# Cross attention with its probabilities transposed by DMAs, values computed a batch ahead, and scores as two products

## The chip, the cores and the metric

The kernel runs on one core of one Trainium2 chip. The metric is the device time in microseconds (us) of one launch; lower is better. Engines are named as in the profile: PE is TensorE (PEld its weight loads), DVE is VectorE, ACT is ScalarE, POOL is GpSimd, SP is SyncE, which here only issues DMAs.

## The reference

One layer in three parts: cross attention, self attention with relative positions, and a low-rank causal attention with a mixture of experts. The change touches the first part alone:

```python
q = split_heads(layernorm(x) @ WQ.T + bq)        # 8 batches of 64 queries, 16 heads of 32
k = split_heads(ctx @ WK.T + bk)                 # 8 batches of 1601 keys, ctx has 512 columns
v = split_heads(ctx @ WV.T + bv)
scores = einsum('bhqd,bhkd->bhqk', q, k) / sqrt(32)
scores = where(mask == 0, 1e-9, scores)
attn = softmax(scores, axis=-1)
out = einsum('bhqk,bhkd->bhqd', attn, v) ...     # then @ WO.T + bo
```

## The kernel before, in words

`cross_attention` (L319 to L730) follows a short stage for the queries and is followed by the output projection and the other two parts, which the change leaves as they are. All products are made of fp16 halves: a number is kept as a high half (rounded by ACT) and a low half (the rest, subtracted by DVE), and a product is three matmuls, low times high, high times low and high times high (`three`, L639).

Per batch the kernel computes the keys in 16 jobs `K` (4 chunks of head dimensions by 4 pieces of 402 keys, each 12 matmuls of 402 columns) and the values in 13 jobs `V` (128 keys each, the last 65; 12 matmuls of 512 columns). Each job fills one of the three PSUM banks of `x_ring`; ACT makes the high half (L444, L449), DVE the low half (L524), and then the bank is free for the job three places later. Two key chunks are held in `kT`, one batch's values in `v`; the first four `V` jobs of a batch run at the end of the batch before it.

The heads are worked in 8 pairs `p`. A pair's scores (`S`, L658) fill 128 rows by 1608 columns in four other PSUM banks. `q_s` holds each head's queries in 128 rows, zero outside the 32 rows of the head. DVE multiplies the scores by the 0/1 mask into `x_prob` (L555), then adds the mask's other term and takes the row maximum (`M`: memset, L563, L567). ACT takes exponentials and row sums (`E`, L453). PE transposes the fp32 probabilities in 13 tiles, in four groups `PT` that go through `x_ring` as jobs too (L710); ACT and DVE split each group into the halves of `x_probT` (L486, L524). After the first group DVE also makes the reciprocal of the row sum (L612, L615). `PV` (L721) multiplies `x_probT` by the values, 39 matmuls of 64 columns; ACT scales the result out of PSUM (`O`, L510). The context is split into halves a batch ahead, in 4 pieces `C` (ACT L114, then POOL for pieces 0 and 1 and DVE for 2 and 3, L122); `Q` and `A` are the next batch's queries and masks.

`batch_steps` writes all of this out as one list of steps, and each engine walks the same list in order, doing its own part of each step:

```python
middle = [("PT", a, 1), ("PV", a, 0), ("PT", a, 2), ("PT", a, 3)]                          # a = p - 1
rest = [("M" + mark, at)] + between + middle[:1] + [("E" + mark, at)] + middle[1:]
return [("S" + mark, at)] + before + [("PT", a, 0)] + rest + after
```

So a pair's exponentials are taken in one iteration and its products with the values follow in the next one. SP issues the loads of the next batch's context, queries and masks (L397, L407 to L417) and the store of a batch's output (L419).

Of the kernel before, what the change touches and what calls it, by code (L numbers as in the profile page):

```python
# [11 lines left out]
F16 = mybir.dt.float16  # L12
# [113 lines left out]
def query_stage(nc, io, keep):  # L126


    with ExitStack() as ctx:
# [24 lines left out]
        with nc.Block() as block:  # L154
# [62 lines left out]
            def _(pe):  # L217
# [32 lines left out]
NG = -(-NKT // 4)  # L250
EARLY = 4
KEYS_AHEAD = [("K", 0, j) for j in range(NC)] + [("K", 1, j) for j in range(NC - 1)]

FIRST_STEPS = (KEYS_AHEAD[:NC] + [("V", 0), ("S", 0), ("V", 1), ("M", 0), ("V", 2), ("E", 0), ("V", 3)]
               + KEYS_AHEAD[NC:])


def pair_steps(p, between, after):


    a = p - 1
    mark, at = ("", p) if p < NP else ("'", 0)
    before = [("PV", a - 1, g) for g in range(1, NG)] + [("O", a - 1)] if a else []

    ahead = {5: [("C", 2)], 6: [("C", 3)], 7: [("Q",)]}.get(p, [])
    middle = [("PT", a, 1), ("PV", a, 0), ("PT", a, 2), ("PT", a, 3)]
    if p == NP:

        rest = between + middle + [("M" + mark, at), ("E" + mark, at)]
    elif ahead:  # L270
        rest = ahead + between + middle[:1] + [("M" + mark, at)] + middle[1:] + [("E" + mark, at)]
    else:
        rest = [("M" + mark, at)] + between + middle[:1] + [("E" + mark, at)] + middle[1:]
    return [("S" + mark, at)] + before + [("PT", a, 0)] + rest + after


def batch_steps(more):


    out = []  # L280
    for p in range(1, NP + 1):
        c = (p + 1) // 2
        between = [("K", c % NK, NC - 1), ("K", (c + 1) % NK, 0)] if p % 2 else [("K", (c + 1) % NK, 1), ("K", (c + 1) % NK, 2)]

        after = {3: [("C", 0)], 4: [("C", 1)], 7: [("A",)]}.get(p, [])
        if p == 1:
            between = [("V", 4), ("V", 5)] + between + [("V", 6), ("V", 7)]
            after = [("V", kt) for kt in range(8, NKT)]
        out += pair_steps(p, between, after)
    p = NP - 1  # L290
    out += [("PV", p, 1), ("V'", 0), ("PV", p, 2), ("V'", 1), ("PV", p, 3), ("O", p), ("V'", 2), ("V'", 3)]
    ahead = ("C", "Q", "A", "S'", "M'", "E'", "V'")
    return [s for s in out if more or not (s[0] in ahead or s in KEYS_AHEAD)]


def jobs(steps):

    return [s for s in steps if s[0] in ("V", "V'", "K", "PT")]
# [1691 lines left out]
```

## Time and profile before

| what | value |
|---|---|
| runs | 1556.56 us median of 3 (1556.1 to 1558.41) |
| the profiled execution | 1552.86 us, its span 1551.1 us |
| PE, PEld, DVE, ACT busy, whole span | 1375.2, 908.6, 1028.8, 768.3 us |
| granted TensorE clock, mean of the span | 0.942 |
| cross attention, from its first key product to the store of the last batch | 32.8 to 940.4 us |

The span is the time from the first to the last instruction. Busy time is the union of an engine's instructions; for matmuls it includes a modelled tail, so the distance between starts, not the mean duration, tells what one costs in a row.

### The profile page before, as it was taken

What the parts mean: (1) busy time and instruction counts of PE and PEld (TensorE: products, weight loads), DVE (VectorE), ACT (ScalarE), POOL (GpSimd) and SP (SyncE); (2) the same over time, 40 slices, a digit from 0 to 9 for tenths busy, and PEclk for the clock granted to TensorE, in tenths of its full rate; (3) what the DMA queues carried; (4) which work ended last, traced back from release to release, by engine and by line L of the source; (5) the groups of instructions that cost most, each with busy time, mean ns of one, the idle gap of its engine ahead of it and who ended that gap; (6) DMA issues with size and microseconds to landing.
All of it is one profiled execution on the core that took longest, in us unless ns stands there. A gap on an engine that the chain in (4) does not pass through costs nothing. (4 is left out here: it accounts for less than half of the span.)

```text
span 1551.1 us, 30685 instructions
## 1 busy us (share of the span) xinstructions
PE 1375.2 (89%) x12426; PEld 908.6 (59%) x12426; DVE 1028.8 (66%) x1613; ACT 768.3 (50%) x1134; POOL 113.9 (7%) x53
## 2 busy tenths in 40 slices
PE   6999998999998998999999985895946679999995
PEld 3456556566465465565565563464724477888884
DVE  4558568468478377487487482534466788999982
ACT  3346346346355355265364352620113467888882
POOL 0001000000010010010010000000100101111210
PEclk9999999999999999999999997995578779999998
DMA  7300300300300300300300005097011459999991
GB/s 240 101 1 23 94 1 23 93 23 1 93 22 1 93 23 1 93 23 5 89 23 5 1 1 217 0 217 137 1 34 51 181 206 345 367 369 366 372 327 41
DMA packets 93280, 166.89 MB, mean 108 GB/s; under 512 B 16720, under 2 KB 51152, under 8 KB 93008
## 3 DMA queue, kind: packets, MB, share of 16 engines
q1 hardware_dynamic: 90304, 157.32, 30.4%
q0 software_dynamic: 2848, 7.60, 2.6%
q8 instruction: 111, 1.82, 0.5%
q14 instruction: 17, 0.14, 0.0%
HBM read 149.18 MB, written 16.78 MB: 107 GB/s over the span
## 5 line engine op out<-in xcount | busy, mean ns | idle before, releaser
L642 PE MATMUL x_ring<-wv_s,ctx_s 128*128 128x512 f16 (+1 forms) x1248 | 276.6, 379 | 2.2 <-DVE x_probT L524 2.2
L642 PE MATMUL x_ring<-ctx_s,wk_s 128*128 128x402 f16 x1536 | 271.6, 333 | 4.0 <-DVE ctx_s L122 2.4
L1477 DVE SCALAR_TENSOR_TENSOR e_w<-e_raw,e_w 128x2048 f16<-128x2048 f32 x90 | 204.3, 2287 | 27.8 <-ACT e_w L1473 27.8
L642 PEld LDWEIGHTS x_ring<-ctx_s,wk_s 128*128 128x128 f16 x1536 | 150.0, 98 | 109.6 <-DVE ctx_s L122 2.8
L642 PEld LDWEIGHTS x_ring<-wv_s,ctx_s 128*128 128x128 f16 (+1 forms) x1248 | 121.4, 99 | 140.2 <-DVE x_probT L524 3.7
L524 DVE SCALAR_TENSOR_TENSOR x_probT<-x_ring,x_probT 128x512 f16<-128x512 f32 (+1 forms) x256 | 144.3, 585 | 57.9 <-ACT x_probT L486 57.1
L524 DVE SCALAR_TENSOR_TENSOR x_v<-x_ring,x_v 128x512 f16<-128x512 f32 (+1 forms) x104 | 71.9, 691 | 164.2 <-ACT x_v L449 164.2
L1473 ACT ACTIVATE e_w<-e_raw 128x2048 f16<-128x2048 f32 x90 | 169.4, 1902 | 0.0
L1685 PE MATMUL e_ps<-e_outT,e_w 128*128 128x128 f16 x2880 | 165.4, 220 | 2.6 <-DVE e_w L1477 1.4
L1685 PEld LDWEIGHTS e_ps<-e_outT,e_w 128*128 128x128 f16 x2880 | 163.3, 99 | 3.3 <-DVE e_w L1477 1.6
L710 PE MATMUL x_ring<-const,x_prob 128*128 128x128 f32 (+1 forms) x832 | 139.4, 284 | 24.8 <-ACT x_prob L453 15.3
L449 ACT ACTIVATE x_v<-x_ring 128x512 f16<-128x512 f32 (+1 forms) x104 | 61.9, 595 | 180.0 <-PE x_ring L642 180.0
L444 ACT ACTIVATE x_kT<-x_ring,bias_k 128x402 f16<-128x402 f32 x128 | 75.9, 593 | 145.4 <-PE x_ring L642 145.4
L642 PE MATMUL x_ps_s<-x_kT,x_q_s 128*128 128x402 f16 x768 | 141.5, 333 | 0.5 <-DVE x_kT L524 0.3
L486 ACT ACTIVATE x_probT<-x_ring 128x512 f16<-128x512 f32 (+1 forms) x256 | 123.9, 512 | 35.3 <-PE x_ring L710 34.5
L453 ACT ACTIVATE x_prob<-x_prob,x_negmax 128x1608 f32<-128x1608 f32 x64 | 104.7, 1635 | 62.1 <-DVE x_negmax L567 62.0
L555 DVE TENSOR_TENSOR x_prob<-x_ps_s,x_mask 128x1608 f32<-128x1608 f32 x64 | 116.8, 1825 | 16.0 <-PE x_ps_s L642 15.0
L710 PEld LDWEIGHTS x_ring<-const,x_prob 128*128 128x128 f32 (+1 forms) x832 | 95.8, 142 | 49.6 <-DVE x_kT L524 19.8
L563 DVE CUSTOM_DVE_ANT_0 x_prob<-x_prob,x_mask_add 128x1608 f32<-128x1608 f32 x64 | 124.1, 1939 | 0.0
L642 PE MATMUL x_ps_o<-x_v,x_probT 128*128 128x64 f16 (+1 forms) x2496 | 102.9, 194 | 17.3 <-DVE x_probT L524 17.3
L642 PEld LDWEIGHTS x_ps_o<-x_v,x_probT 128*128 128x128 f16 (+1 forms) x2496 | 94.6, 98 | 35.2 <-DVE x_probT L524 22.4
L524 DVE SCALAR_TENSOR_TENSOR x_kT<-x_ring,bias_k,x_kT 128x402 f16<-128x402 f32 x128 | 80.4, 634 | 52.4 <-ACT x_kT L444 51.4
(251 smaller groups left out, 1389.8 us busy)
## 6 DMA issues: line engine op xcount, KB each, us to landing
e_raw<-in_w SPq DMA_DIRECT2D x90, 1024.0 KB, 7.2
ctx_raw<-in_ctxT SPq DMA_DIRECT2D x32, 804.0 KB, 6.6
x_mask_raw<-in_mask SPq DMA_DIRECT2D x16, 400.2 KB, 9.4
scratch_k_rel<-p_x SPq DMA_DIRECT2D x8, 256.0 KB, 3.3
scratch_k_rel<-p_attnT SPq DMA_DIRECT2D x8, 256.0 KB, 4.8
scratch_q_rel<-p_x SPq DMA_DIRECT2D x8, 256.0 KB, 5.7
scratch_q_rel<-p_attnT SPq DMA_DIRECT2D x8, 256.0 KB, 4.5
k_rel<-scratch_k_rel POOLq DMA_DIRECT2D x2, 1024.0 KB, 14.3
```

The costliest lines, as they stand in the source:

```text
L444: nc.scalar.activation(kT[:, c % 2, 0, j * KC:(j + 1) * KC], bank[:, 0:KC], ACT.Identity, bias=bias_k[:, c:c + 1]).then_inc(job_hi, 1)
L449: nc.scalar.activation(v[0:n, 0, kt, :], bank[0:n, :], ACT.Copy, scale=V_SCALE / W_SCALE).then_inc(job_hi, 1)
L453: nc.scalar.activation(prob[:, p % 2, :], prob[:, p % 2, :], ACT.Exp, bias=negmax[:, p % 2:p % 2 + 1], scale=SCALE / W_SCALE, accum_out=to ...
L486: nc.scalar.activation(probT[0:n, 0, 4 * g:4 * g + len(group(g)), :], bank[0:n, 0:w].rearrange("p (a c) -> p a c", c=P), ACT.Copy, scale=P ...
L524: return nc.vector.scalar_tensor_tensor(out=out, in0=psum, scalar=scale, in1=hi, op0=op, op1=ALU.subtract)
L555: nc.vector.tensor_tensor(prob[:, p % 2, :].rearrange("p (c n) -> p c n", n=KC), ps_s[:, :, 0:KC], mask01[:].rearrange("p (c n) -> p c n", ...
L563: nc.vector.tensor_tensor_reduce(out=prob[:, k, :], in0=prob[:, k, :], in1=mask_add[:], scale=1.0, scalar=LOWEST, op0=ALU.add, op1=ALU.max ...
L642: last = nc.tensor.matmul(out, a(i), b(j), start=(start and n == 0), stop=(stop and n == 2))
L710: last = nc.tensor.transpose(bank[0:n, a * P:(a + 1) * P], prob[:, p % 2, kt * P:kt * P + n], ident)
L1473: self.nc.scalar.activation(self.part(n, 0), self.raw[:, n % RAW], ACT.Copy, scale=W_SCALE).then_inc(self.w_hi, 1)
L1477: self.nc.vector.scalar_tensor_tensor(out=self.part(n, 1), in0=self.raw[:, n % RAW], scalar=W_SCALE, in1=self.part(n, 0), op0=ALU.mult, op ...
L1685: last = nc.tensor.matmul(to, a(i), b(j), start=(start and n == 0), stop=(stop and n == 2))
```

## The change

Four edits, all in cross attention.

1. The order of work. `pair_steps` and `batch_steps` are replaced by `iteration`: each of a batch's 8 iterations is `S(p)`, one job, `L(p-1)`, `M(p)`, a second job, `PV(p-2)`, `E(p)`, `H(p)`, the other jobs, `O(p-2)`. Eight `V` jobs and six `K` jobs of the next batch now run in the last three iterations, and `v` is held twice. The loop over batches takes two batches a round; SP's part is written out for all 8.
2. Transposing. The groups `PT` go. ACT makes the high half of the probabilities before they are transposed (`H`, one instruction of 128 x 1608) and DVE the low half (`L`, one of 128 x 1608), both in SBUF. SP issues a transposing DMA for each half of each pair, 128 x 1664 fp16 into 13 tiles of 128 x 128. `PV(p)` waits for both.
3. Scores. `kT` now holds, for each of the two head pairs of a chunk, the high halves of its 64 rows on those rows and the low halves of the same on the other 64. High queries times this stack gives two of the three products at once, so a pair's scores take 8 matmuls (4 of them of 64 rows) where they took 12. The high and low halves of a `K` job are each made by two instructions of 64 rows, and the high halves of the queries by 8 instructions of 64 rows.
4. SP's order. The transposes share SP's queue with the loads. A batch's three first context pieces, queries and masks are issued at its start; the last context piece is issued in the fifth iteration behind the transposes of pairs 3 and 4; the store of the batch before goes out in the second iteration.

```diff
+def iteration(p, jobs, early=(), middle=(), lag=2):
+    low = [("L", p - 1)] if p >= 1 or lag == 2 else []
+    product, read = ([("PV", p - 2)], [("O", p - 2)]) if p >= 2 or lag == 2 else ([], [])
+    return ([("S", p), jobs[0]] + list(early) + low + [("M", p), jobs[1]] + product + list(middle)
+            + [("E", p), ("H", p)] + list(jobs[2:]) + read)
...
+        out = (iteration(0, mixed(keys_of(1, 2, 3), values_of(8, 9, 10)))
+               + iteration(1, mixed(keys_of(2, 0, 1), values_of(11, 12)))
+               + iteration(2, keys_of(2, 2, 3)))
+    out += iteration(3, keys_of(3, 0, 1), middle=[("C", 0)]) + iteration(4, keys_of(3, 2, 3), middle=[("C", 1)])
+    out += iteration(5, keys_of(0, 0, 1, mark="'") + values_of(0, 1, mark="'"), middle=[("C", 2), ("C", 3)])
+    out += iteration(6, mixed(keys_of(0, 2, 3, mark="'"), values_of(2, 3, 4, mark="'")))
+    out += iteration(7, mixed(keys_of(1, 0, 1, mark="'"), values_of(5, 6, 7, mark="'")), early=[("Q",)], middle=[("A",)])
+    if not more:
+        out = [s for s in out if s[0] not in ("C", "Q", "A", "K'", "V'")]
+        out += [("L", NP - 1), ("PV", NP - 2), ("O", NP - 2), ("PV", NP - 1), ("O", NP - 1)]
...
-        v = sb("v", [P, 2, NKT, D], F16)
+        v = sb("v", [P, 2, 2, NKT, D], F16)
-        probT = sb("probT", [P, 2, NKT, P], F16)
+        prob_s = sb("prob_s", [P, 2, 2, NKT * P], F16)
+        probT = sb("probT", [P, 2, 2, NKT, P], F16)
...
+                def turn(a, p, part):
+                    n, k = a.pair(p), p % 2
+                    sp.wait_ge((p_hi, p_lo)[part], n + 1)
+                    if part == 0 and not (a.first and p < 2):
+                        sp.wait_ge(o_done, n - 1)
+                    sp.dma_start_transpose(probT[:, k, part], prob_s[:, k, part]).then_inc(
+                        turned[part][k], 16)
...
+                    for p in range(NP):
+                        if p or not a.first:
+                            turn(a, p - 1, 1)
+                        turn(a, p, 0)
+                        if p == 1 and not a.first:
+                            store(a)
+                        if p == 4:
...
+                            if a.more:
+                                sp.wait_ge(ctx_ready[0], b + 2)
+                                load_context(sp, io, keep, b + 1, NC - 1, 0)
...
                 def keys(bank, c, j):
-                    nc.scalar.activation(kT[:, c % 2, 0, j * KC:(j + 1) * KC], bank[:, 0:KC], ACT.Identity,
-                                         bias=bias_k[:, c:c + 1]).then_inc(job_hi, 1)
+                    for u in range(2):
+                        rows = slice(u * 64, u * 64 + 64)
+                        last = nc.scalar.activation(kT[rows, c % 2, u, j * KC:(j + 1) * KC], bank[rows, 0:KC], ACT.Identity,
+                                                    bias=bias_k[rows, c:c + 1])
+                    last.then_inc(job_hi, 1)
...
+                def high(a, p):
+                    n, k = a.pair(p), p % 2
+                    act.wait_ge(exp_done, n + 1)
...
+                    nc.scalar.activation(prob_s[:, k, 0, 0:KPAD], prob[:, k, :], ACT.Copy, scale=P_SCALE).then_inc(p_hi, 1)
...
+                    for u in range(2):
+                        rows, other = (slice(w * 64, w * 64 + 64) for w in (u, 1 - u))
+                        last = low(kT[other, c % 2, u, cols], bank[rows, 0:KC], kT[rows, c % 2, u, cols], bias_k[rows, c:c + 1])
+                    last.then_inc(job_lo, 1)
...
+                def low_halves(a, p):
...
+                    dve.wait_ge(p_hi, n + 1)
...
+                    low(prob_s[:, k, 1, 0:KPAD], prob[:, k, :], prob_s[:, k, 0, 0:KPAD], P_SCALE).then_inc(p_lo, 1)
...
+                    for j in range(NC):
+                        rows = slice(p % 2 * 64, p % 2 * 64 + 64)
+                        keys_j = kT[:, p // 2 % 2, p % 2, j * KC:(j + 1) * KC]
+                        nc.tensor.matmul(ps_s[:, j, 0:KC], q_s[rows, 1, 2 * p:2 * p + 2, :].rearrange("p h s -> p (h s)"),
+                                         keys_j[rows], start=True, stop=False)
+                        last = nc.tensor.matmul(ps_s[:, j, 0:KC], q_s[:, 0, 2 * p:2 * p + 2, :].rearrange("p h s -> p (h s)"),
+                                                keys_j, start=False, stop=True)
...
+                def outputs(a, p):
...
+                    for part in range(2):
+                        pe.wait_ge(turned[part][k], 16 * (NP // 2 * a.b + p // 2 + 1))
```

## Rows read from the trace of the kernel before

**Rows 1.** Busy times by stretch: cross attention, one batch (length; PE, PEld, DVE, ACT, POOL; PEclk, DMA).
```profile
32.80:940.40 907.60, 859.72 (x6880) 521.84 (x6880) 599.70 (x1001) 446.25 (x806) 43.83 (x14) 1.00 0.13 37
400.05:512.60 112.55, 107.29 (x862) 65.00 (x861) 75.33 (x125) 56.32 (x102) 6.25 (x2) 1.00 0.14 40
```

**Rows 2.** Timeline: unbroken runs of PE's instructions, one for each kind.
```profile
418.93 13.12 PE L642 MATMUL x_ring<-wv_s,ctx_s 128*128 128x512 f16 x60 [0.28 <-DVE x_probT L524]
...
443.00 1.05 PE L642 MATMUL x_ps_o<-x_v,x_probT 128*128 128x64 f16 x27
...
444.36 4.24 PE L642 MATMUL x_ring<-ctx_s,wk_s 128*128 128x402 f16 x24
...
450.12 2.21 PE L642 MATMUL x_ps_s<-x_kT,x_q_s 128*128 128x402 f16 x12
...
920.02 1.06 PE L710 MATMUL x_ring<-const,x_prob 128*128 128x128 f32 x8 [0.70 <-ACT x_prob L453]
```

**Rows 3.** Timeline: two mask products in a row, one pair with two key jobs.
```profile
443.50 1.82 DVE L555 TENSOR_TENSOR x_prob<-x_ps_s,x_mask 128x1608 f32<-128x1608 f32 x1
...
452.66 1.82 DVE L555 TENSOR_TENSOR x_prob<-x_ps_s,x_mask 128x1608 f32<-128x1608 f32 x1
```

**Rows 4.** Groups of the batch 400.05 to 512.60: DVE's and ACT's instructions (count, busy, mean ns, idle before).
```profile
L524 DVE SCALAR_TENSOR_TENSOR x_probT<-x_ring,x_probT 128x512 f16<-128x512 f32 x24 | 16.5, 687 | 6.6 <-ACT x_probT L486 6.5
...
L563 DVE CUSTOM_DVE_ANT_0 x_prob<-x_prob,x_mask_add 128x1608 f32<-128x1608 f32 x8 | 15.6, 1954 | 0.0
...
L486 ACT ACTIVATE x_probT<-x_ring 128x512 f16<-128x512 f32 x24 | 14.3, 594 | 3.9 <-PE x_ring L710 3.8
...
L444 ACT ACTIVATE x_kT<-x_ring,bias_k 128x402 f16<-128x402 f32 x16 | 9.5, 593 | 17.9 <-PE x_ring L642 17.9
...
L114 ACT ACTIVATE ctx_s<-ctx_raw 128x1608 f16<-128x1608 f32 x4 | 6.2, 1545 | 0.1
L510 ACT ACTIVATE x_out_b<-x_ps_o,x_rtotal 64x32 f32<-64x32 f32 x16 | 4.5, 280 | 4.1 <-PE x_ps_o L642 3.9
L122 DVE TENSOR_TENSOR ctx_s<-ctx_raw,ctx_s 128x1608 f16<-128x1608 f32 x2 | 3.7, 1834 | 1.2 <-ACT ctx_s L114 1.2
...
L440 ACT ACTIVATE x_q_s<-x_q_raw,const 128x256 f16<-128x256 f32 x4 | 1.7, 496 | 0.0
```

**Rows 5.** Timeline: what follows what on DVE and ACT within a pair.
```profile
436.86 0.14 DVE L612 TENSOR_SCALAR x_rtotal<-x_total 128x1 f32<-128x1 f32 x1
...
439.18 0.64 DVE L524 SCALAR_TENSOR_TENSOR x_kT<-x_ring,bias_k,x_kT 128x402 f16<-128x402 f32 x1
...
449.61 1.64 ACT L453 ACTIVATE x_prob<-x_prob,x_negmax 128x1608 f32<-128x1608 f32 x1
...
451.23 0.75 ACT L486 ACTIVATE x_probT<-x_ring 128x512 f16<-128x512 f32 x2
...
458.47 1.18 DVE L524 SCALAR_TENSOR_TENSOR x_kT<-x_ring,bias_k,x_kT 128x402 f16<-128x402 f32 x2
```

**Rows 6.** DMA: 1055 to 1063 us (packets), one context piece alone at 119.5 us (us to landing).
```profile
DMA packets 5028, 1.28 MB, mean 160 GB/s; under 512 B 5028, under 2 KB 5028, under 8 KB 5028
...
ctx_raw<-in_ctxT SPq DMA_DIRECT2D x1, 804.0 KB, 4.4
```

**Rows 7.** Timeline: POOL's subtraction and the row maximum beside it.
```profile
453.49 3.13 POOL L122 TENSOR_TENSOR ctx_s<-ctx_raw,ctx_s 128x1608 f16<-128x1608 f32 x1 [100.06 <-ACT ctx_s L114]
...
455.49 2.83 DVE L563 CUSTOM_DVE_ANT_0 x_prob<-x_prob,x_mask_add 128x1608 f32<-128x1608 f32 x1
```

**Rows 8.** Timeline: PE's first scores and SP's last store (start, length, engine, instruction).
```profile
46.61 2.21 PE L642 MATMUL x_ps_s<-x_kT,x_q_s 128*128 128x402 f16 x12 [0.31 <-DVE x_kT L524]
...
940.43 0.52 SPq L423 DMA_DIRECT2D scratch_attn<-x_out_b  x1
```

**Rows 9.** Busy times by stretch, end of the last batch (columns as in rows 1).
```profile
917.00:932.00 15.00, 9.48 (x134) 7.31 (x132) 13.37 (x26) 8.41 (x17) 0.00 (x0) 0.97 0.01 1
932.20:934.60 2.40, 2.06 (x20) 1.93 (x21) 0.14 (x1) 1.63 (x4) 0.00 (x0) 0.50 0.00 0
```

More of the change, by code:

```diff
@@ new lines, in keys_of, with values_of, mixed, batch_steps @@
+def keys_of(c, *pieces, mark=""):
+    return [("K" + mark, c, j) for j in pieces]
+def values_of(*tiles, mark=""):
+    return [("V" + mark, kt) for kt in tiles]
+def mixed(keys, values):
+    return [keys[0], values[0], keys[1]] + values[1:]
+def batch_steps(first, more):
+    if first:
+        out = (keys_of(0, 0) + [("C0", NC - 1)] + keys_of(0, 1) + [("Q0",), ("A0",)] + keys_of(0, 2, 3)
+               + iteration(0, keys_of(1, 0) + values_of(0) + keys_of(1, 1) + values_of(1) + keys_of(1, 2, 3) + values_of(2, 3), lag=0)
+               + iteration(1, values_of(4, 5) + keys_of(2, 0, 1) + values_of(6, 7, 8, 9, 10, 11, 12), lag=0)
+               + iteration(2, keys_of(2, 2, 3), lag=0))
+    else:
+        out = (iteration(0, mixed(keys_of(1, 2, 3), values_of(8, 9, 10)))
[8 more added lines that the diff above has]
+        out += [("L", NP - 1), ("PV", NP - 2), ("O", NP - 2), ("PV", NP - 1), ("O", NP - 1)]
+    return out
@@ L426, in cross_attention @@
+                for b in range(B):
+                    body(Batch(b, b % 2, first=b == 0, more=b < B - 1))
             POOL_PIECES = (0, 1)
@@ L515, in _, with low @@
-                batches(act, first, body)
+                            exponentials(a, s[1])
+                        elif s[0] == "H":
+                            high(a, s[1])
+                        elif s[0] == "O":
+                            outputs(a, s[1])
+                batches(act, body)
             @block.vector
             def _(dve):
-                def low(out, psum, hi, scale=None):
-                    if scale is None:
-                        return nc.vector.tensor_tensor(out, psum, hi, ALU.subtract)
+                def low(out, psum, hi, scale):
@@ new lines, in outputs @@
+                def outputs(a, p):
+                    n, k, h = a.pair(p), p % 2, p % NP
+                    if p == 0:
+                        pe.wait_ge(job_lo, a.done(("V", NKT - 1)))
+                    for part in range(2):
+                        pe.wait_ge(turned[part][k], 16 * (NP // 2 * a.b + p // 2 + 1))
+                    if not (a.first and p == 0):
+                        pe.wait_ge(o_read, 2 * n)
+                    for kt in range(NKT):
+                        m = tile_keys(kt)
+                        last = three(ps_o[:, k * 64:k * 64 + 64], lambda i: probT[0:m, k, i, kt, :],
+                                     lambda i: v[0:m, a.half(p), i, kt, h * 64:(h + 1) * 64], kt == 0, kt == NKT - 1)
+                    last.then_inc(o_done, 1)
@@ new lines, in body @@
+                def body(a):
+                    n = 0
+                    for s in a.steps:
+                        if s in a.jobs:
+                            if a.first and n < NC:
+                                pe.wait_ge(ctx_ready[n], 1)
+                            user = bank_user(0 if a.first else 1, n)
+                            if user is not None:
+                                pe.wait_ge(job_lo, a.before(n) - user + 1)
+                            bank = a.bank(n)
+                            n += 1
+                        if s[0] in ("K", "K'"):
+                            if s[0] == "K'" and s[1] == 0:
+                                pe.wait_ge(ctx_ready[s[2]], a.b + 2)
```

444 lines of the change are left out of this document (184 added, 260 removed).

## Prediction

> **What bounds the kernel now.** I read the busy times by stretch first. Cross attention takes 907.6 of 1551.1 us, and one batch of its loop 112.5 us, of which PE is busy 107.3, DVE 75.3 and ACT 56.3, at full clock [rows 1]. The reader is to see that PE is the bound and that 5 us of a batch are its waits. All the change's work is in this stretch; the rest of the span is taken as it is.
>
> What PE's work costs I took from unbroken runs in the timeline, since mean durations overlap [rows 2]. 24 matmuls of 402 columns take 4.24 us with a tail of some 0.16, so 0.170 each and 2.04 for a K job; 60 of 512 columns take 13.12, so 0.216 each and 2.59 for a V job; 12 score matmuls cost 2.04 with their tail off; 8 transposes take 1.06 with a tail near 0.2, so 0.11 each; 27 products with the values take 1.05, so 0.037 each. A pair with two K jobs is then 2.04 (scores) + 4.08 (two K) + 13 x 0.11 (PT) + 39 x 0.037 (PV) = 9.0 us, and two such mask products lie 9.16 apart [rows 3]. The price list holds.
>
> **What PE loses.** 104 transposes a batch, 11.5 us, and 32 score matmuls, 5.4 us. What stays per batch is 16 x 2.04 + 13 x 2.59 + 8 x 1.36 + 8 x 1.44 = 88.7 us. The 64-row matmuls I cost like the full ones: they stream the same 402 columns. If PE stayed the bound, a batch would gain 19 to 23 us.
>
> **What DVE and ACT get.** From DVE go the low halves of 32 groups, 18 us (24 of 687 ns and 8 short ones); it gets 8 `L`, whose nearest row is the context's subtraction, 1834 ns at the same shape [rows 4], 14.7 us. A K job's low half becomes two instructions of the same 402 columns; two in a row take 1.18 us where one takes 0.64 [rows 5], 9 us a batch. DVE's 75 become about 81 us. ACT loses 24 of 594 ns and 8 short ones and gets 8 `H` (the context's high half has their shape, 1545 ns), a second high half for each K job and 4 more for the queries [rows 4]: 56 become about 63. By busy time PE would still lead, 88.7 to 81 to 63.
>
> **The step that decides.** Every engine walks one list in order, so I followed a pair around it. Before `M(p)` DVE must do `L(p-1)`, which waits for ACT's `H(p-1)`; but ahead of `L(p-1)` stands the iteration's first job, whose high half ACT makes only after `H(p-1)` and `O`. So there is a ring: `O` 0.58 (two of 280 ns), K high 1.08 (two of 593 ns, the second 0.48 behind the first, as in the 0.75 us that a long and a short one take), K low 1.18, `L` 1.83, reciprocal and `M` 2.32 (436.86 to 439.18), `E` 1.73 (449.61 to 451.23 and its accumulator's read), `H` 1.54 [rows 4, 5]: 10.3, with six handovers 10.4 us. None of it overlaps itself. A pair with two K jobs took 9.16 and will take 10.4, though PE's work in it falls to 6.9. Iterations 2, 3 and 4 are such.
>
> Walking the others in the same way, from `M` to `M`:
> - 0 to 1, 14.6: PE (S, 3 V, 2 K and PV are 14.65).
> - 1 to 2, 13.4: ring, two more high halves, a wait for scores.
> - 2 to 5, 31.2: the ring three times.
> - 5 to 6, 15.0: ring, two V high halves 1.2, and 3 for the last context piece. Its load now stands in SP's queue behind pair 4's transpose and takes 4.4 us [rows 6]; it was there long before. Behind ACT's wait for it stand `E(5)` and `H(5)`.
> - 6 to 7, 16.7: ring, K and two V high halves 2.3, queries 8 x 0.4 and DVE's last of them.
> - 7 to 0, 14.3: PE.
>
> That is 105.2. POOL's subtractions now fall on the ring: beside one, a row maximum took 2.83 in place of 1.83 [rows 7]. Two a batch make between 0 and 2 us; I take 1.3, between. **A batch takes 106.5 in place of 112.5.**
>
> **The transposing DMA** has no row. One moves 128 x 1664 x 2 bytes. Lower bound: 1664 pieces of 256 bytes at the rate of a stretch in which all packets were of that size, 5028 in 8 us [rows 6]: 2.65 us. Upper bound: at the same rate, in pieces of 32 bytes (16 rows of one column), 13312 of them: 21 us. I take the lower, because a source row is 3328 bytes and a tile's row 256, and 5 us to landing (a piece of 804 KB takes 4.4). Then two take 5.3 of a ring of 10.4. PV comes a whole iteration after `L`, and where it still waits, some 3 us in iterations 3 to 5, PE has that to spare: its slack of 3.5 us in a short pair is the cover, and without it a batch would pay 9 us. The transpose of pair 7's low half stands behind the next batch's first loads, 3.3 MB or at most 18 us at 4.4 a piece; it is wanted 22 us after them, so nothing. SP's store moves up and waits for nothing late. Values a batch ahead remove no wait by themselves (PE is full there now); they even out the jobs, which the walk has.
>
> **The ends.** First scores start at 46.6 as now [rows 8]. PE's iterations 0 and 1 of the first batch take 19.9 and 28.8 (it has 14 jobs more), `M(2)` ends at 104; 31.2 + 15 + 16.7 + 14.3 and POOL's share bring the second batch's `M(0)` to 182.5. Six batches of 106.5 end at 822. In the last, 14.6 + 13.4 + 20.8 lead to `M(4)`; then no jobs are left and the ring is `L`, reciprocal, `M`, `E`, `H`, 7.5 us, three times: `M(7)` at 893. `E` and `H` 3.3, `L` 1.8, transpose 5, PV and `O` 2.1: the store goes out at 905.5 where it was at 940.4 [rows 8]. **Minus 35 us**: 1552.9 becomes 1518 for the profiled execution, which lies 3.7 under the median of the runs; 1522 by the median. I say 1520.
>
> **Rivals.** (1) *The ring is looser and PE or DVE the bound*: `L`, `H` or the 64-row halves quicker than their nearest rows. The larger of PE and DVE, summed per iteration, gives 95 us a batch, 17.5 less than before: with the ends some 6 x 11.5 + 10 under my 1520, 1440. For it: PE's removed 17 us are certain. Against: the order of the list. Chance 0.18.
>
> (2) *The transposes become the bound*, slower than before. Place: SP's queue, 16 of them a batch. They decide when 16 T exceeds 112.5, T = 7.0 us; over 5.2 they already stretch the short pairs. At 21 us a batch takes 339 and the launch 1557 + 8 x 227 = 3370. For it: nothing in this trace moves columns, and small packets are its slowest. Against: long rows on both sides. Chance 0.20.
> The Trainium skill has a rule that speaks for it (VectorE: DVE Perf Modes, "The three transpose paths"): 1309 ns for a 128 x 128 transpose by DMA, 390 by TensorE. If the 13 tiles went one after another a DMA would take 17 us, an estimate, and a batch 272. No run here shows the DMA; PE's 0.11 us per tile in a row [rows 2] is far below the page's 390, so its figures are of single ones.
>
> (3) *PE's clock falls in its new waits.* With PE busy 63% it held 0.97; right behind, after waits, it stood at 0.50 [rows 9], the lower of its two levels, 1.2 GHz. PE would be busy 83% but stand some 3.5 us at a time in iterations 3 to 6. Were iteration 6 then run at the lower level, its 14.65 us of work would cost up to 7 more a batch: 1575. It decides from 4.5 us a batch. Chance 0.10, a third of it still faster.
>
> (4) *It does not do what it says*: the doubled halves and the ring eat the whole gain, 1554 to 1560. Chance 0.04.
>
> **How the numbers follow.** My forecast, bound by the ring at 103 to 110 us a batch (1485 to 1550), gets 0.48. 0.2%, 3 us, is what a measurement of this kernel can tell from no change. Faster: 0.48 + 0.18 + 0.03, taken 0.68; same 0.04; slower 0.28. The range 1425 to 1590 takes in the forecast, (1), (3), (4) and the mildest of (2), and leaves out nearly 0.2.
>
> **What would show it.** Right: mask products 10 to 11 us apart in iterations 2 to 4; PE busy 83% of a batch and DVE 78%; `H` near 1.5 and `L` near 1.8 us; transposes landing in 3 to 6 us; ACT waiting for the last context piece. Wrong: transposes 7 us apart or more while DVE and ACT idle (2); mask products 8.5 apart (1); a clock under 0.95 in the loop (3); a batch outside 103 to 110.

## The result, and the profile after

The changed kernel takes 1606.94 us (median of 4 runs, 1605.32 to 1607.87); the kernel before took 1556.33 beside it. The ratio is 1.0322, with a 95% interval of 1.0304 to 1.0340. The forecast was 1520 and faster, the range ended at 1590: sign and range are both wrong. The profiled execution's span is 1603.2 us, 52 more than before; cross attention now lasts from 34.8 to the last store at 992.62, where it lasted from 32.8 to 940.43 [rows 8]. The loss lies in this stage.

First the busy times by stretch: the stage, one batch of the loop, and two neighbouring stretches of that batch (columns as in [rows 1]).

```profile
34.80:992.60 957.80, 812.52 (x5792) 411.68 (x5792) 698.37 (x938) 529.65 (x774) 46.25 (x14) 0.92 0.44 92
309.13:423.69 114.56, 100.39 (x720) 50.89 (x719) 88.24 (x118) 66.66 (x98) 6.61 (x2) 0.93 0.45 99
347.00:357.70 10.70, 9.38 (x82) 5.14 (x82) 8.40 (x14) 7.75 (x10) 0.54 (x1) 1.00 0.43 81
357.70:371.00 13.30, 7.66 (x63) 4.24 (x61) 11.09 (x15) 7.74 (x10) 3.38 (x2) 0.80 0.34 64
```

Against [rows 1]: a batch has 142 recorded matmuls fewer (136 by the list), yet PE is busy 100.4 us of 114.6 where it was busy 107.3 of 112.5, and its clock is 0.93 where it was 1.00. DVE rose from 75 to 88, ACT from 56 to 67. No engine is full: the order of the work is the bound. The two last lines are two short iterations, cut at the row maxima. By the list PE has the same 71 matmuls in each; the cuts put 82 into the first and 63 into the second. One lasts 10.7 us, the next 13.3, and POOL's column tells them apart.

The ring that the forecast walked stands in the timeline of the first of these. It starts at the row maximum at 347.01 (L614) and ends at the next one, at 357.73.

```profile
347.01 1.83 DVE L614 CUSTOM_DVE_ANT_0 x_prob<-x_prob,x_mask_add 128x1608 f32<-128x1608 f32 x1
...
349.07 1.64 ACT L510 ACTIVATE x_prob<-x_prob,x_negmax 128x1608 f32<-128x1608 f32 x1 [3.45 <-DVE x_negmax L618]
...
350.91 1.54 ACT L520 ACTIVATE x_prob_s<-x_prob 128x1608 f16<-128x1608 f32 x1
352.48 0.59 ACT L529 ACTIVATE x_out_b<-x_ps_o,x_rtotal 64x32 f32<-64x32 f32 x2
353.10 2.42 ACT L497 ACTIVATE x_kT<-x_ring,bias_k 64x402 f16<-64x402 f32 x4
...
353.13 1.31 PE L678 MATMUL x_ps_o<-x_v,x_probT 128*128 128x64 f16 x39 [1.32 <-ACT x_out_b L529]
354.33 1.29 DVE L569 SCALAR_TENSOR_TENSOR x_kT<-x_ring,bias_k,x_kT 64x402 f16<-64x402 f32 x2 [2.11 <-ACT x_kT L497]
...
355.64 1.83 DVE L569 SCALAR_TENSOR_TENSOR x_prob_s<-x_prob,x_prob_s 128x1608 f16<-128x1608 f32 x1
...
357.16 3.31 POOL L122 TENSOR_TENSOR ctx_s<-ctx_raw,ctx_s 128x1608 f16<-128x1608 f32 x1 [97.85 <-ACT ctx_s L114]
...
357.73 4.43 DVE L614 CUSTOM_DVE_ANT_0 x_prob<-x_prob,x_mask_add 128x1608 f32<-128x1608 f32 x1
```

Each step starts where the one before ends, on alternating engines: `M` 2.06, `E` 1.84, `H` 1.57, `O` 0.62, K high 1.23 (two of the four at 353.10), K low 1.31, `L` 1.75, reciprocal 0.34: 10.72 us. The idle times in brackets say the same from the other side: ACT stood 3.45 us for DVE's maximum, DVE 2.11 for ACT's halves, PE 1.32 for ACT's `O`. The last line is what the forecast priced too low: beside POOL's subtraction the maximum takes 4.43 us in place of 1.83. It does so twice in each of seven batches; the source view counts 64 maxima of median 1834 and longest 4428 ns.

Two more places, the scores' matmuls and the DMAs (here the page's line of the queue, with its packets, MB and share of the span, then two kinds of issue in the batch 309 to 424, with KB and median us to landing):

```profile
323.33 0.34 PE L704 MATMUL x_ps_s<-x_kT,x_q_s 64*128 64x402 f16 x1
323.60 0.34 PE L706 MATMUL x_ps_s<-x_kT,x_q_s 128*128 128x402 f16 x1
323.88 0.34 PE L704 MATMUL x_ps_s<-x_kT,x_q_s 64*128 64x402 f16 x1
```
```profile
q1 hardware_dynamic: 307392, 211.87, 48.3%
```
```profile
ctx_raw<-in_ctxT SPq DMA_DIRECT2D x5, 804.0 KB, 6.4
...
x_probT<-x_prob_s SPq DMA_TRANSPOSE x17, 3.8
```

A 64-row and a 128-row matmul in turn start 0.275 us apart, where equal ones of as many columns start 0.170 apart [rows 2]: 8 take 2.2 us where 12 took 2.04. A transpose lands in 3.8 us.

Lastly ACT in iteration 7, and the step from one batch to the next. The PE and DVE lines at 305.21 and 311.41 are from one such step, those at 419.57 and 431.06 from the next; the last line is from the step after two more batches.

```profile
408.74 1.19 ACT L497 ACTIVATE x_kT<-x_ring,bias_k 64x402 f16<-64x402 f32 x2 [2.03 <-PE x_ring L678]
409.96 4.17 ACT L489 ACTIVATE x_q_s<-x_q_raw,const 64x256 f16<-64x256 f32 x8
```
```profile
305.21 2.76 PE L678 MATMUL x_ring<-wv_s,ctx_s 128*128 128x512 f16 x12 [2.51 <-DVE x_v L569]
...
311.41 1.82 DVE L604 TENSOR_TENSOR x_prob<-x_ps_s,x_mask 128x1608 f32<-128x1608 f32 x1
...
419.57 4.45 PE L678 MATMUL x_ring<-wv_s,ctx_s 128*128 128x512 f16 x12 [2.51 <-DVE x_v L569]
...
431.06 1.83 DVE L604 TENSOR_TENSOR x_prob<-x_ps_s,x_mask 128x1608 f32<-128x1608 f32 x1 [5.20 <-issue]
...
666.02 1.83 DVE L604 TENSOR_TENSOR x_prob<-x_ps_s,x_mask 128x1608 f32<-128x1608 f32 x1 [3.57 <-issue]
```

**Distances of the row maxima**, the mean over the six batch-to-batch steps from 201.86 to 903.94, beside the forecast (which had them 105.2 in all and 1.3 for POOL beside them):

| iterations | measured | forecast |
|---|---|---|
| 0 to 1 | 15.0 | 14.6 |
| 1 to 2 | 15.4 (14.7 where the clock stayed up, up to 16.7) | 13.4 |
| 2 to 3 | 10.7 | 10.4 |
| 3 to 4, 4 to 5 | 13.2, 13.3 (each with a long maximum, 2.6) | 10.4, 10.4 |
| 5 to 6 | 14.25 | 15.0 |
| 6 to 7 | 18.2 | 16.7 |
| 7 to 0 | 16.8 (14.8 to 19.65) | 14.3 |
| a batch | 117.0 | 106.5 |

### The profile page after: what moved, and what is told of

The parts are those of the page before. It is cut to its first block and busy times, and to the rows that moved or that the text cites. A ratio compares the mean times of both kernels' runs of the same rounds, so it can differ in the third digit from the quotient of the medians.

```text
span 1603.2 us, 27649 instructions
## 1 busy us (share of the span) xinstructions
PE 1329.8 (83%) x11338; PEld 798.9 (50%) x11338; DVE 1127.5 (70%) x1550; ACT 851.6 (53%) x1102; POOL 116.3 (7%) x53
## 5 line engine op out<-in xcount | busy, mean ns | idle before, releaser
L678 PE MATMUL x_ring<-ctx_s,wk_s 128*128 128x402 f16 x1536 | 298.5, 351 | 27.0 <-DVE x_kT L569 15.2
L569 DVE SCALAR_TENSOR_TENSOR x_kT<-x_ring,bias_k,x_kT 64x402 f16<-64x402 f32 x256 | 162.7, 636 | 186.1 <-ACT x_kT L497 182.8
L497 ACT ACTIVATE x_kT<-x_ring,bias_k 64x402 f16<-64x402 f32 x256 | 150.7, 589 | 100.1 <-PE x_ring L678 97.1
L614 DVE CUSTOM_DVE_ANT_0 x_prob<-x_prob,x_mask_add 128x1608 f32<-128x1608 f32 x64 | 153.6, 2400 | 0.0
L569 DVE SCALAR_TENSOR_TENSOR x_prob_s<-x_prob,x_prob_s 128x1608 f16<-128x1608 f32 x64 | 117.3, 1833 | 5.4 <-ACT x_prob_s L520 3.6
L122 POOL TENSOR_TENSOR ctx_s<-ctx_raw,ctx_s 128x1608 f16<-128x1608 f32 x14 | 46.3, 3304 | 798.0 <-ACT ctx_s L114 798.0
L520 ACT ACTIVATE x_prob_s<-x_prob 128x1608 f16<-128x1608 f32 x64 | 98.8, 1543 | 4.0
L704 PE MATMUL x_ps_s<-x_kT,x_q_s 64*128 64x402 f16 x256 | 93.5, 365 | 5.8 <-DVE x_kT L569 5.8
L706 PE MATMUL x_ps_s<-x_kT,x_q_s 128*128 128x402 f16 x256 | 94.1, 368 | 0.0
L1699 PE MATMUL e_ps<-e_w,e_gT 128*128 128x512 f16 x360 | 83.3, 389 | 7.1 <-issue 3.8
```

The costliest lines, as they stand in the source:

```text
L497: last = nc.scalar.activation(kT[rows, c % 2, u, j * KC:(j + 1) * KC], bank[rows, 0:KC], ACT.Identity, bias=bias_k[rows, c:c + 1])
L520: nc.scalar.activation(prob_s[:, k, 0, 0:KPAD], prob[:, k, :], ACT.Copy, scale=P_SCALE).then_inc(p_hi, 1)
L569: return nc.vector.scalar_tensor_tensor(out=out, in0=psum, scalar=scale, in1=hi, op0=op, op1=ALU.subtract)
L614: nc.vector.tensor_tensor_reduce(out=prob[:, k, :], in0=prob[:, k, :], in1=mask_add[:], scale=1.0, scalar=LOWEST, op0=ALU.add, op1=ALU.max ...
L678: last = nc.tensor.matmul(out, a(i), b(j), start=(start and n == 0), stop=(stop and n == 2))
L704: nc.tensor.matmul(ps_s[:, j, 0:KC], q_s[rows, 1, 2 * p:2 * p + 2, :].rearrange("p h s -> p (h s)"), keys_j[rows], start=True, stop=False)
```

## The experiments

The theory after the result: the ring bounds the loop, and what made it slower than before is what lies on it, POOL's lock on DVE and the score edit's doubled instructions. The rivals: the transposing DMAs, and PE (its alternating matmuls and its clock). Each kernel ran beside the kernel before on the same chip (its medians there lay between 1553 and 1557); unless said otherwise it is the changed kernel with the edit shown. Differences of two kernels below are of their medians; by the ratios they come out within 6 us of these, and runs of one kernel spread by up to 18 us, so with four runs each a difference under some 10 us is not clear of noise. A batch is the mean distance from one batch's maxima or mask loads to the next.

**1. POOL's subtractions given to DVE.**

```diff
-            POOL_PIECES = (0, 1)
+            POOL_PIECES = ()
...
```


> The changed kernel with POOL's two subtractions per batch given to DVE (same place in the list). In the changed kernel a row maximum beside POOL's subtraction takes 4.43 us in place of 1.83, twice a batch, on the ring (row maximum, exponentials, high half, output, key high half, key low half, low half, row maximum). Ring theory: those 2 x 2.6 us a batch go, DVE's two added subtractions of 1.83 fit in its idle time before the next mask product, so 7 x 5.2 = 36 us less, about 1571 us. Rival, transposes or PE set the pace: no gain, or some 2 us a batch more from DVE's added 3.7 us, 1607 to 1620.

Measured: 1571.59 us, ratio 1.0129 (1.0103 to 1.0155), a batch 110.8; all maxima take 1.83. DVE does more work and the kernel is 35 us faster, 5 us for each of the seven batches in which POOL works, which is the 2 x 2.6 us. (The batch of 110.8, 6 less than before the edit, is from the profiled execution, and that one was 10 us faster than the median.) The trace shows a second effect: in all six batches the step 1 to 2 is now 14.7 us, and the clock of 200 to 860 us is 0.96 where it was 0.93. Still, the kernel remains slower than before: POOL is not the whole cause.

**2. The 64-row matmuls first, then the 128-row ones.** The arithmetic is the same.

```diff
                         nc.tensor.matmul(ps_s[:, j, 0:KC], q_s[rows, 1, 2 * p:2 * p + 2, :].rearrange("p h s -> p (h s)"),
                                          keys_j[rows], start=True, stop=False)
+                    for j in range(NC):
+                        keys_j = kT[:, p // 2 % 2, p % 2, j * KC:(j + 1) * KC]
                         last = nc.tensor.matmul(ps_s[:, j, 0:KC], q_s[:, 0, 2 * p:2 * p + 2, :].rearrange("p h s -> p (h s)"),
                                                 keys_j, start=False, stop=True)
```


> Only the order of the 8 score matmuls differs: the four of 64 rows first, then the four of 128 rows. In the changed kernel they alternate and start 0.275 us apart, where matmuls of the same 402 columns start 0.170 apart. Theory, the change of row count between neighbours costs the 0.105: scores take 8 x 0.17 + 0.1 = 1.5 us in place of 2.2, which shows in the three iterations in which PE is full: 7 x 3 x 0.7 = 15 us less, about 1592. Rival, a 64-row matmul is itself dear: distances stay at 0.275 or become 0.38 and 0.17, and the time stays within 3 us of 1607.

Measured: 1599.87 us, ratio 1.0290 (1.0256 to 1.0324). PE's timeline shows the pitch back:

```profile
318.02 0.86 PE L704 MATMUL x_ps_s<-x_kT,x_q_s 64*128 64x402 f16 x4
318.81 0.86 PE L708 MATMUL x_ps_s<-x_kT,x_q_s 128*128 128x402 f16 x4
```

Four start in 0.79 us, so it is the alternation and not the 64 rows that costs. The scores take 1.6 us in place of 2.2. The launch gains 7 us, and since the two intervals touch, this price is only roughly known; this run expected 15.

**3. The score edit undone**: three products, whole halves of keys (one instruction each) and queries (4 instructions), all else as changed.

```diff
-                    for u in range(2):
-                        rows = slice(u * 64, u * 64 + 64)
-                        last = nc.scalar.activation(kT[rows, c % 2, u, j * KC:(j + 1) * KC], bank[rows, 0:KC], ...
+                    nc.scalar.activation(kT[:, c % 2, 0, j * KC:(j + 1) * KC], bank[:, 0:KC], ...
...
```


> The score edit undone: three products of 128 rows, key and query halves made by one instruction each, as before; transposing DMAs, values ahead and the order stay. Ring theory: each ring loses one 64-row high half (0.60 us) and one low half (0.65), further ones in iterations with more key jobs, and scores cost PE 2.04 in place of 2.2: 1.25 x 8 to 10 us a batch, 7.5 x 9 = 70 less, 1535 to 1550. Rival, the score edit helps because PE is the bound: it gets slower, above 1607. Rival, transposes set the pace: no change.

Measured: 1502.43 us, ratio 0.9649 (0.9605 to 0.9692), a batch 103.6. The direction was expected, the size not: 105 us, and alone enough to turn the loss into a gain.

**4. `L` ahead of the iteration's first job.** The score edit stays.

```diff
-    return ([("S", p), jobs[0]] + list(early) + low + [("M", p), jobs[1]] + product + list(middle)
+    return ([("S", p)] + low + [jobs[0]] + list(early) + [("M", p), jobs[1]] + product + list(middle)
```


> Only the list's order differs: the low half of the pair before stands ahead of the iteration's first job. Ring theory: the output's scaling (0.59) and the first job's high half (1.2) leave the ring, since ACT does them while DVE makes the low half: 1.8 us in each of the 5 iterations that the ring sets, 7 x 5 x 1.8 = 63 less, about 1545. Rival, the low half is now late more often and DVE waits for it before the job's low half, so PE's banks come free later: PE's waits grow in the iterations with five jobs and half the gain or all of it is lost, 1575 to 1610.

Measured: 1502.73 us, ratio 0.9685 (0.9660 to 0.9710), a batch 103.5. With `L` behind the job the ring holds K high, K low and `O`; with `L` first DVE may start it when `H` is done. Short pairs are 9.0 us apart where they were 10.7 to 13.3, and no maximum stands beside POOL any more (they all take 1.83). That second effect was not expected; the 35 us of run 1 on top of the 63 expected make most of the 104.

**5. Both**, the diffs of runs 3 and 4 together.

> Both edits that helped most together, on the changed kernel: three score products with whole halves of keys and queries, and the low half ahead of the iteration's first job. Ring theory: in a short pair the ring becomes low half 1.83, reciprocal 0.3, key low half 0.64, row maximum 2.03, exponentials 1.73, high half 1.54, 8.1 us, and PE's work in it is 7.6; a batch should be near PE's 94 plus some waits, about 98 to 100: 7 x 3 less than with either alone, about 1475 to 1485. Rival, the two edits take out the same time (both only bring PE to its bound): no more than 5 us under the better of the two, 1497 to 1502.

Measured: **1441.63 us, ratio 0.9290 (0.9247 to 0.9333)**, a batch 95.7. This beats both kernels, and lies 33 us under the 1475 to 1485 that were expected. The busy times of 200 to 860 us, of this version:

```profile
200.00:860.00 660.00, 606.18 (x4988) 346.92 (x4984) 466.71 (x670) 350.21 (x506) 50.16 (x13) 0.97 0.57 119
```

PE is busy 92% of it. In the short pairs the maxima are 8.0 to 8.2 us apart, and PE's work in one is 7.6 by the prices from [rows 2] (scores 2.04, two key jobs 4.08, `PV` 1.44).

**6. `M` ahead of the first job as well**, on top of run 5.

```diff
-    return ([("S", p)] + low + [jobs[0]] + list(early) + [("M", p), jobs[1]] + product + list(middle)
+    return ([("S", p)] + low + [("M", p), jobs[0]] + list(early) + [jobs[1]] + product + list(middle)
```


> As the run before, with the row maximum too ahead of the iteration's first job. The ring is then low half, reciprocal, row maximum, exponentials, high half alone, 7.5 us, under PE's 7.6; but DVE frees the first job's bank 2 us later. Ring theory: if the ring still bound the short pairs, 5 to 15 us less than that run; if PE binds, the same within 3 us. Rival, banks: PE waits for the late bank, 5 to 20 us more.

Measured: 1446.35 us, ratio 0.9302 (0.9257 to 0.9348): nothing gained. Short pairs fell to 7.5 to 7.7 us and most of the long ones grew. The ring is no longer the bound there.

**7. A second, spare transpose ahead of each one**, of a buffer of zeros into a spare one.

```diff
+                    sp.dma_start_transpose(spareT[:, m % 2], spare[:]).then_inc(spare_turned[m % 2], 16)
                     sp.dma_start_transpose(probT[:, k, part], prob_s[:, k, part]).then_inc(
```


> The changed kernel with a second transposing DMA of the same size, from and to spare tiles, issued ahead of each: 256 in place of 128. Theory, transposes are hidden: one holds SP for some 1.5 us and lands after 3.9, so two put 1.5 to 2.5 us on each landing, and PE has that to spare: within 5 us of 1607. Rival, the transposes set the pace (which would also be why PE waits before its value products): 128 more at 1.5 us or more on that path, 60 to 190 us more.

Measured: 1630.54 us, ratio 1.0479 (1.0422 to 1.0536). Twice the transposes cost 24 us, 0.19 us for each one added. The issues of 200 to 860 us in that run:

```profile
x_probT<-x_prob_s SPq DMA_TRANSPOSE x88, 4.4
x_spareT<-x_spare SPq DMA_TRANSPOSE x88, 4.1
```

They land in 4.4 us where they took 3.8. Two of the 3 us that a batch grew stand between iterations 5 and 6 (16.3 for 14.25): ACT waits 5.1 us for the last context piece, which is behind the transposes in the queue, where it waited 3.0. The transposes of the changed kernel are nearly hidden; neither expectation held exactly (within 5 us, or over 60), the first was much the nearer.

**8. The score edit alone, on the kernel before.** Its order and PE's transposes stay; the diff is the change's third edit, as the change section has it for `keys`, the low halves and the scores.

> The kernel before with the score edit alone: eight score matmuls on stacked keys, key halves in two instructions each, high query halves in eight; PE's transposes, values and order as before. By the distances seen, scores cost PE 2.2 us in place of 2.04, and ACT and DVE get 0.6 us more per key job. Theory, the edit is a loss by itself: PE 1.3 us a batch more, and DVE's later halves make PE wait: 8 x 2 to 5 us, 1570 to 1600 beside 1556. Rival, it gains because PE is the bound and 32 matmuls fewer count: 1515 to 1545.

Measured: 1676.95 us, ratio 1.0785 (1.0728 to 1.0843), a batch 129. The expectation was far too mild, and the edit costs 121 us where there is no ring of `L` and `H` at all. That needed splitting.

**9. The kernel before with the doubled halves alone**: high and low half of a key job by two instructions of 64 rows, into the old layout; scores and queries as before.

```diff
-                    nc.scalar.activation(kT[:, c % 2, 0, j * KC:(j + 1) * KC], bank[:, 0:KC], ACT.Identity,
-                                         bias=bias_k[:, c:c + 1]).then_inc(job_hi, 1)
+                    for u in range(2):
+                        rows = slice(u * 64, u * 64 + 64)
+                        last = nc.scalar.activation(kT[rows, c % 2, 0, j * KC:(j + 1) * KC], bank[rows, 0:KC], ...
+                    last.then_inc(job_hi, 1)
...
```


> The kernel before with each key job's high and low half made by two instructions of 64 rows; scores as before. It splits the 15 us a batch that the score edit alone costs the kernel before. If the doubled halves are most of it (each key job holds its bank 0.5 us longer on ACT and 0.55 on DVE, and the PE transposes that share the banks wait behind that, 16 jobs a batch), a batch goes from 112.5 to 121-125 and the launch to 1630-1655. If the alternating score matmuls are, this comes out at 1553-1575.

Measured: 1635.37 us, ratio 1.0532 (1.0478 to 1.0585), a batch 122. The costliest groups of 200 to 860 us in this run, DVE's low halves and PE's transposes:

```profile
L527 DVE SCALAR_TENSOR_TENSOR x_kT<-x_ring,bias_k,x_kT 64x402 f16<-64x402 f32 x172 | 109.3, 635 | 31.6 <-ACT x_kT L446 29.6
...
L716 PE MATMUL x_ring<-const,x_prob 128*128 128x128 f32 (+1 forms) x559 | 94.7, 282 | 57.1 <-DVE x_kT L527 47.0 <-ACT x_prob L456 9.1 <-DVE x_v L527 0.9
```

A half of 64 rows takes 635 ns on DVE, the time of a whole one [rows 5]. PE's transposes, which share the three banks with the key jobs, wait 47.0 us for these low halves. In the same stretch of the kernel before they waited 3.6:

```profile
L710 PE MATMUL x_ring<-const,x_prob 128*128 128x128 f32 (+1 forms) x615 | 102.7, 282 | 19.0 <-ACT x_prob L453 11.5 <-DVE x_kT L524 3.6 <-DVE x_v L524 0.8
```

By the length of a batch that is 8.7 us a batch in place of 0.6, most of the 10 that a batch grew. On this kernel the mechanism is the time that a bank is held.

**10. The kernel before with the alternating matmuls alone**, halves of keys and queries as before. It leaves out part of the scores: the low queries meet the rows of one head pair only, and high times low or high times high is missing from each bank.

```diff
-                        last = three(ps_s[:, j, 0:KC], lambda i: q_s[:, i, 2 * p:2 * p + 2, :].rearrange("p h s -> p (h s)"),
-                                     lambda i: kT[:, p // 2 % 2, i, j * KC:(j + 1) * KC], True, True)
+                        rows = slice(p % 2 * 64, p % 2 * 64 + 64)
+                        nc.tensor.matmul(ps_s[:, j, 0:KC], q_s[rows, 1, 2 * p:2 * p + 2, :].rearrange("p h s -> p (h s)"),
+                                         kT[rows, p // 2 % 2, 0, j * KC:(j + 1) * KC], start=True, stop=False)
+                        last = nc.tensor.matmul(ps_s[:, j, 0:KC], q_s[:, 0, 2 * p:2 * p + 2, :].rearrange("p h s -> p (h s)"),
+                                                kT[:, p // 2 % 2, 1 if j == NC - 1 else 0, j * KC:(j + 1) * KC], start=False, stop=True)
```

> The kernel before with its scores taken by 4 matmuls of 64 rows alternating with 4 of 128 rows, halves of keys and queries as before; the low-times-high part for one of the two head pairs of a chunk and most of the high-times-low part are left out of the scores. If alternating costs only what the rows show (2.2 us where 12 equal ones take 2.04), a batch pays 1 to 2 us and the launch is 1560-1572. If the alternating carries the score edit's loss by itself (clock or weight loads), 1620 or more.

Measured: 1561.75 us, ratio 1.0040 (1.0017 to 1.0062): 5 us.

**11. The changed kernel with three products and whole queries, but the doubled halves**: run 3, and on it the diff of run 9.

> The changed kernel with scores in three products again and the queries' halves in 4 instructions, but each key job's halves still in two instructions of 64 rows. With both undone a launch took 1502 against 1607. If the doubled halves in the ring are most of the score edit's cost (1.1 us for each of 16 key jobs a batch), this stays at 1570-1595; if the alternating matmuls and the queries are, it falls to 1515-1540.

Measured: 1573.87 us, ratio 1.0126 (1.0076 to 1.0176). Beside run 3 (1502) the doubled halves cost 71 us; 33 are left for the queries and the matmuls. The three short pairs of a batch are 10.7, 13.2 and 13.3 us apart here and 9.2, 11.7 and 11.8 in run 3: 1.5 each, near the 1.3 us by which K high and K low grew on the ring.

**12. Run 5 with POOL's work given to DVE** (the diff of run 1).

> The changed kernel with the score edit undone, the low half of the probabilities ahead of the iteration's first job, and POOL's two subtractions a batch given to DVE. The row maxima were no longer slowed by POOL in the version with the first two, and PE was its bound, so this should be within 8 us of its 1441; if DVE has become the bound, the 3.7 us more a batch would give 1465.

Measured: 1446.82 us, ratio 0.9299 (0.9247 to 0.9351), the same as run 5 within the noise. Where no maximum meets POOL, POOL costs nothing that shows.

**13. Run 11 with the queries' high halves in 8 instructions of 64 rows.**

```diff
                     for h in range(4):
-                        nc.scalar.activation(q_s[:, 0, h::4, :], q_raw[:], ACT.Copy, ...
+                        for half in range(2):
+                            rows = slice(half * 64, half * 64 + 64)
+                            last = nc.scalar.activation(q_s[rows, 0, h::4, :], q_raw[rows], ACT.Copy, ...
...
```


> The version of the changed kernel with three products and the key jobs' halves in two instructions (1573.9), and the queries' high halves again in 8 instructions of 64 rows. Between that version and the changed kernel lie 33 us: the alternating products and these 8 instructions. If the queries are the greater part (2 us of ACT more a batch, on the ring in iteration 7, and what the clock loses behind it), this comes out at 1585-1600. If they cost only their own time, 7 x 2 = 14 us: 1585-1590; if they are hidden, 1572-1578.

Measured: 1592.98 us, ratio 1.0226 (1.0191 to 1.0260): 19 us over run 11. Of the 15 between the two profiled executions 10 are in the loop (a batch 114.8 for 113.4, with the step 6 to 7 at 18.1 for 16.4) and 2 are an earlier start of the stage in run 11's.

**14. Run 11 with the alternating matmuls**, by the diff of run 10; it leaves out the same parts.

> The same version (1573.9) with the scores by 8 alternating matmuls and the queries in 4 instructions; high times low is left out of three of the four score banks and the low queries meet only the rows of one head pair. If the alternating products cost what they do in the kernel before (5 us a launch), 1575-1582; if they lower PE's clock or lengthen the iterations that PE bounds by more, 1590-1600. With the other run: the two shares should add up to about 33.

Measured: 1589.94 us, ratio 1.0194 (1.0143 to 1.0245): 16 us over run 11 by the medians, 11 by the ratios, and the intervals of the two touch. Of the 9 us between the profiled executions 6 are in the loop (a batch 114.3 for 113.4) and 2.6 are the earlier start of the stage in run 11's. With runs 2 and 10 the alternating matmuls thus cost some 5 to 16 us, and not the main share. By the medians runs 13 and 14 add up to 35 where 33 were to be explained; so close a sum is partly luck. On the changed kernel the score edit's 105 us are some 71 for the doubled key halves, and the rest, by the medians 19 and 16, for the queries and the matmuls.

## Why the prediction was wrong

**The mechanism was right for the short pairs.** The ring was named with its members. It gave 10.4 us, and the one short pair without POOL beside its maximum is 10.7 in all six steps. PE is not the bound, so rival (1) is out: run 5 shows that it needed another order first. The transposes, rival (2), are hidden: 3.8 us to landing, forecast 5, bounds 2.65 to 21. The Trainium skill (VectorE: DVE Perf Modes, "The three transpose paths") has 1309 ns for one 128 x 128 tile; 13 tiles landed in 3.8 us here, so they did not go one after another at that price, which was the condition for the 17 us. ACT did wait for the last context piece, 3.0 us a batch, as the walk had it. Of the signs named, the clock under 0.95 in the loop (0.93) and a batch outside 103 to 110 came, and PE was busy 88% of a batch, not 83%. Rival (4), halves and ring eating the gain, was nearest, and it stopped at no change.

**The sum was mis-sized**, and it failed in these terms. The last store came at 992.6 and was forecast at 905.5, 87 us early. The six batches are 63 of it (702.1 against 639), the first batch and what leads to it 21, the last one 3.

1. *POOL: 1.3 us a batch, measured 5.2.* I took a value between 0 and the 1.00 us of [rows 7] for each of two. In those rows the maximum began 2 us after POOL and lost 1.0 us, nearly the 1.1 in which they overlapped. POOL starts when ACT has made the context's high half, which now falls just ahead of the maximum, so the two overlap nearly whole: POOL 357.16 to 360.47, the maximum ends at 362.16, its own 1.83 after POOL's end or a little less. The right bound was the length of POOL's instruction, 3.3. The Trainium skill has the rule (SBUF — State Buffer, "SBUF: two separate sides"): DVE and GpSimd share a pair of ports; a GpSimd instruction that reads SBUF or a DVE instruction with two SBUF inputs, whichever starts first, holds it to its end, and the other one blocks fully. The trace agrees, 4.43 in place of 1.83, and I had read the row as a mild slowing. Run 1 measures the whole effect as 35 us, 5 a batch.

2. *Score matmuls: 1.36, measured 2.2 us a pair.* "They stream the same columns" holds among equal ones (run 2) and fails when the row counts alternate: 0.275 apart. The certain gain of 5.4 us of PE a batch did not exist; PE needed 1.3 us more than before. In the launch this is some 5 to 16 us (runs 2, 10 and 14), of which only run 10's 5 are clear of noise.

3. *Queries: 8 x 0.4 on ACT, measured 4.17 in all*, with `L(6)` behind DVE's last of them. Most of iteration 6 to 7's 1.5 us.

4. *The ring's members*: K high 1.23 for 1.08, K low 1.31 for 1.18, 0.3 a turn. The step 1 to 2 is 1.3 us over the forecast even where the clock stayed up; run 11 has the same 14.7 and run 3, without the doubled halves, 12.45, so what the walk lacks there comes with the halves.

5. *PE's clock.* Rival (3) was given its own case, with 7 us a batch; it came as a share of every batch. In 347 to 357.7 the clock is 1.00, in the next stretch, where PE stands beside POOL's and DVE's 2.6 us, 0.80. Twelve matmuls after a stop of 2.51 us took 2.76 us at one batch's end and 4.03 to 4.45 at the five others. The 24 after `S(2)`, behind equal stops of 1.94, took from 4.25 to 7.20:

```profile
224.78 5.93 PE L678 MATMUL x_ring<-ctx_s,wk_s 128*128 128x402 f16 x24 [1.94 <-DVE x_kT L569]
340.13 4.25 PE L678 MATMUL x_ring<-ctx_s,wk_s 128*128 128x402 f16 x24 [1.94 <-DVE x_kT L569]
574.83 7.20 PE L678 MATMUL x_ring<-ctx_s,wk_s 128*128 128x402 f16 x24 [1.94 <-DVE x_kT L569]
```

The step 1 to 2 is 15.7, 14.7 and 16.7 in these cases (and 16.1 in a fourth, with 5.63). That is 0.7 us a batch there and some 1.4 in each step 7 to 0 that it hits. Without POOL's stalls (run 1) all six steps 1 to 2 are 14.7, so in this step the clock went with the stalls; what makes the clock fall behind one stop and not behind an equal one, no run shows.

6. *The way from batch to batch*, 16.8 for 14.3. Besides the clock there are 5.20 us (at 431.06) and 3.57 (at 666.02) in which DVE stands for "issue" ahead of the mask product, with the scores complete since 426.1 and 662.5. Both are where the loop jumps back, every second batch; the same step inside a round (311.41) has none. It is not of this execution alone: each of the twelve traces with two batches a round (the changed kernel and runs 1 to 7 and 11 to 14) has such a stand at both of its jumps, of 2.7 to 5.3 us, and the four with one batch a round (the kernel before, runs 8, 9 and 10) have none. It came with the change, then. The two steps with a jump last 19.65 and 18.02 us where the three others that the clock hit last some 16.2, so this is some 5 of the 87 us. What DVE does in this time the profile doesn't show, and no run took it apart.

7. *The first batch.* The first scores start at 52.35, not at 46.6.

```profile
52.35 0.49 PE L704 MATMUL x_ps_s<-x_kT,x_q_s 64*128 64x402 f16 x1 [5.76 <-DVE x_kT L569]
```

Of these 5.7 us 2.0 are a later start of the whole stage. The others (17.5 us from the first key matmul, where it was 13.8) pass behind four key jobs with doubled halves and 8 query instructions, which I had taken as unchanged. The scores themselves then take 3.5 us at the lower level of the clock (0.50 in 52.3 to 56). `M(2)` ends at 119.5 where the forecast had 104, so 10 more of the 21 us lie in the first two iterations; with the score edit undone (run 3) it comes 8 us earlier. They were not taken apart further.

**The deeper fault was to forecast four edits as one.** The doubled halves were in my walk at 0.5 us each on the ring, and I never asked what the kernel would be without them. Runs 9 and 11 say that they cost 79 us on the old kernel and 71 on the new. On the old one each of the 16 key jobs a batch holds one of three banks for 1.2 us more (0.60 us become 1.20 on ACT, 0.64 become 1.29 on DVE), and run 9's trace shows PE's transposes standing behind that. On the new one the short pairs grew by what two members of the ring grew by; how the rest divides between ring and banks is not shown. Of the four edits, one (scores) was a loss on both kernels, and the other three were worth 54 us (run 3). My forecast of minus 35 was nearer to those three alone than to the four.

## What to carry to other kernels

Here halving an instruction's rows halved nothing: a 64-row half of 402 columns cost ACT and DVE what the whole did (589 for 593 ns, 635 for 634). So an edit that saves matmuls by doubling such instructions is to be priced at what stands behind them, the bank's holding time or the turn of the ring, not at the engine's busy share. Where a ring binds, look at which step has been put ahead of its members without need: one `L` moved ahead of one job gave 104 us, about a third of it because the maximum no longer met POOL (run 1). And an edit in four parts is worth four separate forecasts; here the best kernel is three of them and one reordering.

## What the runs showed of the hardware

- Matmuls of 64 and 128 rows in turn start 0.275 us apart, four equal ones in a row 0.170 to 0.20 (402 columns); the weight loads show "issue" of 0.18 ahead of each.
- DVE's row maximum (two fp32 inputs in SBUF) that starts 0.57 us behind POOL's subtraction stands until POOL is done: 4.43 in place of 1.83 us. The stand is inside its recorded time, not ahead of it.
- A transposing DMA of 128 x 1664 fp16, SBUF to SBUF, lands in 3.8 us; twice as many on the queue cost 0.19 us each.
- Where the loop with two batches a round jumps back, DVE stood 2.7 to 5.3 us with nothing to wait for that the profile shows, at all 24 jumps of twelve traces.
- A half of 64 rows and 402 columns takes ACT 589 ns and DVE 635 (run 9), a whole one of 128 rows 593 and 634 (the kernel before).
